# Block scores of a sparse-attention kernel as one F32R product over 128 rows per head, made of high and low parts

## The chip, the cores and the metric

The kernel runs on all 8 cores of one Trainium2 chip. Each core works on two of the 16 images and shares nothing with the others. The metric is the device time of the slowest core in microseconds, the median of several executions.

## The reference, cut to what matters

An image is normalised, goes through a small linear attention, then through four layers of block-sparse attention (with two small feed-forward parts among them), then through a mixture of experts. The change touches only the first step of the block-sparse attention, the scores of every token against the means of all blocks of four keys:

```python
q = (x @ Wq).reshape(b, s, H, DH).transpose(0, 2, 1, 3)      # H = 8 heads, DH = 32
kb = k.reshape(b, H, nb, C, DH)                              # nb = 256 blocks of C = 4 tokens
kc = kb.mean(3)
vc = vb.mean(3)
sc = jnp.einsum('bhsd,bhnd->bhsn', q, kc) * scale
cmask = blk_end[None, :] <= t[:, None]
pc = msoftmax(sc, cmask[None, None])
oc = jnp.einsum('bhsn,bhnd->bhsd', pc, vc)
sel_scores = jnp.where(not_own[None, None], pc, -1.0)
top_idx = jax.lax.top_k(sel_scores, NSEL - 1)[1]
```

The best other block is chosen from these scores, and its keys and values are gathered; so the scores need nearly full 32-bit accuracy, or another block is chosen.

## The kernel before

A core has 1024 tokens of each image. They are cut in two halves (`g` = 0, 1) of 128 blocks each; a **segment** is one half of one image in one layer, 16 in all (`SEGS`), in the order layer, image, half. A segment has four **tiles** of 128 tokens (`r` = 0 to 3), and a tile two **units** (`a` = 0, 1), each with four of the eight heads. So there are 128 units, eight to a segment, and unit 8k is the first of segment k. A unit of the first half scores against 128 blocks (narrow), one of the second half against 256 (wide).

Every engine runs one program in its own order, and semaphores tie them together. On TensorE the loop over units `s` does, in this order: projections of place 0, the scores of unit `s + 1`, the transposes of the exponentials `e` of unit `s`, place 1, the product with the block values, place 2, the gather of unit `s - 1`, the search for the first largest block (`hot`), place 3. In every unit VectorE takes the maximum of the scores, ScalarE the four exponentials (`e_tok`), VectorE marks the largest block, and GpSimd multiplies weights and values and keeps the gates.

The projections of the next segment are put in by the table `HEAD`: (unit relative to the segment's first, place) and the job. `ht` is the normalised input transposed, `qt 0` and `qt 1` are the queries of either group of four heads (512 tokens each, into `qT`, which lies in `big_a`), `kc` is the block means of the keys (`k_mean`), `qk n` and `vg n` are rows of queries, keys, values and gates.

Scores are full 32-bit products. A head has 32 rows of queries and keys, so `score_pair` has two heads at once on different quarters of the array, waits for the first pair (`first_pair`), and does the second pair. Two matmuls that add the mask (L1333) close them. One 32-bit matmul shows as two instructions in the profile.

SyncE's queue has one regular job in the loop: after the last `vg 3` or `qk 3` of segment k it copies the last keys and values of every partition one partition down (`kv_prev`, 127 partitions of 2 KB, L1046), and it waits for that copy before its next transfer:

```python
evacuated(sp, max([("qk", k, R - 1), ("vg", k, R - 1)], key=X_USE.get))
sp.dma_start(kv_prev[1:P, g], kv[0:P - 1, g, R - 1]).then_inc(prev_in, 16)
...
sp.wait_ge(prev_in, 16 * previous_loads(k + 1))
```

## Time and profile before

| what | before |
|---|---|
| median of 3 executions | 1139.66 us (1135.85 to 1140.91) |
| span of the profiled execution, slowest core | 1134.2 us (the other cores from 1125.8) |
| TensorE busy | 1052.4 us, 93% |
| VectorE busy | 872.6 us, 77% |
| ScalarE busy | 756.6 us, 67% |
| GpSimd busy | 681.0 us, 60% |
| share of the chain that ended last | TensorE 39%, VectorE 30%, ScalarE 15%, GpSimd 9% |
| DMA | 14.53 MB, 13 GB/s on average |

The span runs from the first to the last instruction of the core. The three executions' times lie 1.7 to 6.7 us above the profiled span; the median is 5.5 us above it. No time of the profiled execution other than its span is given.

### The profile page before, as it was taken

To read this page: it belongs to the slowest core of one execution; us is meant where nothing else is said; L and a number is where in the kernel's file an instruction comes from. 1 tells how busy PE (TensorE), PEld (TensorE's weight loads), DVE (VectorE), ACT (ScalarE), POOL (GpSimd) and SP (SyncE) were. 2 spreads that over 40 slices of the span, in tenths; PEclk is the share of its full clock that TensorE was granted. 3 is DMA by queue.
4 is the path that set the end of the run, shared out by engine and by line. 5 is a ranking of instruction groups with operands and counts; after the bars stand their busy time and mean duration, and the time that the engine had idled before them with its cause. 6 is when DMAs were issued, how large, how long until landed. Compare 5 with 4: busy or idle time off the path is not lost.

```text
span 1134.2 us, 22780 instructions; the slowest of 8 cores (1125.8 to 1134.2 us)
## 1 busy us (share of the span) xinstructions
PE 1052.4 (93%) x7524; PEld 729.8 (64%) x7524; DVE 872.6 (77%) x1801; ACT 756.6 (67%) x2365; POOL 681.0 (60%) x1072
## 2 busy tenths in 40 slices
PE   4988999999999999889998999999999998998898
PEld 2755566766676677567766676667666765665676
DVE  4363778797878887878877887888788876788786
ACT  2345687868786868667776777787768775864343
POOL 2112557586758684958676767685768677576310
PEclk9989999999999999999998999999999998998999
DMA  4000000000000000000000000000000000001000
GB/s 128 1 19 28 1 10 2 11 1 11 1 10 1 30 1 11 1 11 1 7 5 6 25 2 11 5 7 2 10 6 6 2 10 1 30 1 56 1 19 20
DMA packets 8034, 14.53 MB, mean 13 GB/s; under 512 B 1208, under 2 KB 3968, under 8 KB 7792
## 3 DMA queue, kind: packets, MB, share of 16 engines
q1 hardware_dynamic: 7920, 13.08, 3.6%
q8 instruction: 63, 1.03, 0.4%
q14 instruction: 51, 0.42, 0.1%
HBM read 6.80 MB, written 2.10 MB: 8 GB/s over the span
## 4 chain that ended last, share of the span: by engine, by line
PE 39%; DVE 30%; ACT 15%; POOL 9%; issue 7%; DMA 1%; SPq 0%; DVEq 0%; POOLq 0%; ACTq 0%
ACT e_tok L1136 7%; PE ps L1365 6%; DVE neg_max L1777 5%; PE ps L1326 4%; PE ps L1397 4%; DVE hot L1786 3%; DVE prod L1794 3%; DVE lg L1800 3%; DVE o_tok L1849 2%; POOL own_prod L1517 2%; DVE kv_part L1026 2%; ACT v_sel L1197 2%; PE ps L1412 2%; PE ps L1490 2%; DVE lg L1856 2%
## 5 line engine op out<-in xcount | busy, mean ns | idle before, releaser
L1136 ACT ACTIVATE e_tok<-ps,neg_max 128x128 f32<-128x128 f32 (+1 forms) x384 | 156.5, 423 | 102.8 <-DVE neg_max L1777 102.8
L1365 PE MATMUL ps<-kv_part,hot 128*128 128x256 f32 x1152 | 188.4, 306 | 0.0
L1365 PEld LDWEIGHTS ps<-kv_part,hot 128*128 128x128 f32 x1152 | 155.2, 190 | 18.2 <-issue 10.4
L1326 PE MATMUL ps<-k_mean,big_a 32*128 32x256 f32 (+1 forms) x1024 | 153.8, 376 | 4.0 <-ACT e_tok L1136 3.4
L1794 DVE TENSOR_TENSOR prod<-ps,qs 128x512 f32<-128x512 f32 x128 | 87.7, 685 | 81.9 <-ACT v_sel L1197 81.4
L999 POOL TENSOR_TENSOR terms<-v_sel,pt 128x512 f32<-128x512 f32 x126 | 146.9, 1226 | 4.9
L1849 DVE TENSOR_REDUCE o_tok<-terms 128x256 f32<-128x1792 f32 (+1 forms) x64 | 141.2, 2207 | 1.1 <-POOL terms L1553 1.1
L1786 DVE TENSOR_SCALAR hot<-e_blk,e_top 128x512 bf16<-128x512 f32 x192 | 100.9, 534 | 36.9 <-ACT e_blk L1073 34.4
L1073 ACT ACTIVATE e_blk<-ps 128x512 f32<-128x512 f32 x192 | 116.5, 633 | 18.2 <-PE ps L1397 17.1
L1397 PE MATMUL ps<-const,e_tok 128*128 128x128 f32 x768 | 123.9, 284 | 0.9 <-ACT hot L1073 0.3
L1326 PEld LDWEIGHTS ps<-k_mean,big_a 32*128 32x128 f32 x1024 | 77.2, 184 | 53.4 <-issue 41.0
L1073 ACT ACTIVATE hot<-ps 128x512 fp32r<-128x512 f32 x192 | 111.2, 626 | 0.0
L1517 POOL TENSOR_TENSOR own_prod<-qs,kv 128x256 f32<-128x256 f32 (+1 forms) x64 | 105.7, 1662 | 5.8 <-ACT kv L1073 5.8
L1397 PEld LDWEIGHTS ps<-const,e_tok 128*128 128x128 f32 x768 | 84.1, 141 | 37.3 <-ACT hot L1073 13.9
L1360 PE MATMUL ps<-kv,hot 128*128 128x256 f32 x384 | 102.9, 391 | 0.0
L1197 ACT ACTIVATE v_sel<-ps 128x512 f32<-128x512 f32 x128 | 79.3, 620 | 21.5 <-PE ps L1365 13.2
L1777 DVE TENSOR_REDUCE neg_max<-ps 128x4 f32<-128x512 f32 (+1 forms) x96 | 90.9, 947 | 0.8 <-PE ps L1333 0.7
L1800 DVE TENSOR_REDUCE lg<-prod 128x16 f32<-128x512 f32 x128 | 87.8, 686 | 4.4
L1562 POOL TENSOR_TENSOR terms<-kv,pt 128x256 f32<-128x256 f32 (+1 forms) x64 | 89.6, 1401 | 0.1
L1625 POOL TENSOR_TENSOR sums<-sums,gates 128x24 f32<-128x24 f32 x64 | 15.0, 235 | 112.7 <-DVE sums L1826 111.7
L1136 ACT ACTIVATE e_tok<-ps,neg_last 128x256 f32<-128x256 f32 (+1 forms) x128 | 52.1, 421 | 41.8 <-DVE neg_last L1777 41.8
L1136 ACT ACTIVATION_READ_ACCUMULATOR e_tok<-ps,neg_max 128x1 f32 x384 | 79.6, 207 | 0.0
(241 smaller groups left out, 2306.2 us busy)
## 6 DMA issues: line engine op xcount, KB each, us to landing
kv_prev<-kv SPq DMA_DIRECT2D x16, 254.0 KB
w<-nsa_w SPq DMA_DIRECT2D x1, 1050.0 KB
w<-nsa_w SPq DMA_DIRECT2D x2, 525.0 KB, 3.7
kv<-x SPq DMA_DIRECT2D x2, 512.0 KB, 7.0
x_store<-v_sel SPq DMA_DIRECT2D x2, 512.0 KB, 2.6
qs<-x_store SPq DMA_DIRECT2D x2, 512.0 KB, 3.2
own_prod<-moe_w SPq DMA_DIRECT2D x2, 512.0 KB, 4.8
out<-kv SPq DMA_DIRECT2D x4, 256.0 KB, 2.0
```

The lines of the kernel that those rows point to most:

```text
L999: return engine.tensor_tensor(terms[:, u // CH % 2, a * P:(a + 1) * P, 0:R].rearrange("p (h d) j -> p h j d", h=HC), v_sel[:, u % VSLOTS, ...
L1073: ins = nc.scalar.activation(dst, src, func, **kw)
L1136: nc.scalar.activation(e_tok[:, s % 2, h, 0:n], score(s, h), ACT.Exp, bias=max_of(s)[:, h:h + 1], accum_out=sums[:, t, 0, a * HC + h:a * H ...
L1326: last = nc.tensor.matmul(score(u, h), qT[rows, a, t * P:(t + 1) * P], k_mean[rows, seg // G % 2, a, 0:n], start=pair == 0, stop=False)
L1365: last = nc.tensor.matmul(dst, one, kv_part[:, c, part, a * HC + h, :], start=(c == 0 and part == 0), stop=(c == g and part == PARTS - 1))
L1397: last = nc.tensor.transpose(dst[:, h * P:(h + 1) * P], e_tok[:, s % 2, h, c * P:(c + 1) * P], ident)
L1517: nc.gpsimd.tensor_tensor(own_prod[:, slot:slot + n].rearrange("p j (h d) -> p j h d", h=H), q, keys, ALU.mult).then_inc(own_mul, 1)
L1777: nc.vector.tensor_reduce(max_of(u).rearrange("p (k b) -> p k b", k=PAIRS), scores(u), AX.X, ALU.max, negate=True).then_inc(negmax_ready, 1)
L1786: nc.vector.tensor_scalar(hot0[:, c, :], chunks(e_blk, u)[:, c, :], e_top[:, 0:1], None, ALU.is_ge).then_inc(hot0_ready, 1)
L1794: nc.vector.tensor_tensor(prod[:, u % 2], gathers[:, :, :, 0, :], q.unsqueeze(2).broadcast_to([P, HC, R, DH]), ALU.mult).then_inc(kdot_rea ...
L1800: nc.vector.tensor_reduce(lg[:, t, a * HC:(a + 1) * HC, R:2 * R], prod[:, u % 2], AX.X, ALU.add).then_inc(sel_ready, 1)
L1849: nc.vector.tensor_reduce(o_tok[:, r, :], terms[:, tile % 2, :, 0:terms_count(tile)], AX.X, ALU.add).then_inc(o_ready, 1)
```

## The change

- The queries and the block means are written twice by ScalarE: once as they are, and once rounded to F32R, the high part (`q_high`, which takes the half of `big_a` that is free, and `k_high`). GpSimd subtracts to get the low parts (`q_low`, `k_low`: `split_queries`, `split_keys`).
- SyncE's queue stores the high and low parts to DRAM (`q_store`, `k_store`) and loads them back so that one head's 32 rows stand four times in the 128 partitions: `q_stack` has high, low, high, low, and `k_stack` high, high, low, low. Then one F32R matmul over 128 rows gives all four partial products of a head.
- Per segment that is 2 stores of 512 KB and 4 x 4 loads of 128 KB for the queries (one set of four for each tile, two slots), 2 stores of 128 KB and 4 loads of 128 KB for the keys.
- The two units of the first tile (`FP32_UNITS`) are still scored the old way.
- In every unit all four heads' scores come ahead of all transposes. Before, a wide unit had transposes, pair, transposes, pair.
- `HEAD` has `ht`, `qt 0`, `qt 1` and `kc` one to three places earlier, and VectorE's `block_mean` one unit earlier.
- To make room, `VSLOTS` goes from 6 to 4, `PVSLOTS` from 4 to 2, and `prod` has one buffer.

```diff
-VSLOTS = 6
-PVSLOTS = 4
+VSLOTS = 4
+PVSLOTS = 2
+QSLOTS = 2
+STACK = P // DH
...
-        HEAD = (((-4, 3), "ht"), ((-3, 1), "qt 0"), ((-3, 2), "qt 1"), ((-2, 2), "kc"), ((-2, 2), "qk 0"),
+        HEAD = (((-4, 1), "ht"), ((-4, 3), "qt 0"), ((-3, 1), "qt 1"), ((-3, 2), "kc"), ((-2, 2), "qk 0"),
...
+                    def store_queries(k):
+                        sp.wait_ge(q_split, CH * (k + 1))
+                        for part, src in enumerate((q_high(k), q_low[:])):
+                            sp.dma_start(q_store[k % 2, part].rearrange("a p t -> p a t"), src).then_inc(q_stored, 16)
+
+                    def load_queries(tile):
+                        k, r = divmod(tile, R)
+                        if r == (k == 0):
+                            sp.wait_ge(q_stored, 32 * (k + 1))
+                        if tile >= QSLOTS:
+                            sp.wait_ge(s_ready, CH * (tile - QSLOTS + 1))
+                        for i in range(STACK):
+                            src = q_store[k % 2, i % 2].rearrange("a (h d) (r x) -> d (a h) r x", h=HC, r=R)[:, :, r, :]
+                            sp.dma_start(q_stack[i * DH:(i + 1) * DH, tile % QSLOTS].bitcast(F32), src).then_inc(q_loaded[tile % QSLOTS], 16)
+
+                    def move_keys(k):
+                        sp.wait_ge(k_split, k + 1)
+                        for part, src in enumerate((k_high[:].bitcast(F32), k_low[:])):
+                            sp.dma_start(k_store[k % 2, part].rearrange("a p n -> p a n"), src).then_inc(k_stored, 16)
+                        sp.wait_ge(k_stored, 32 * (k + 1))
...
+                        for i in range(STACK):
+                            src = k_store[k % 2, i // 2].rearrange("a (h d) n -> d (a h) n", h=HC)
+                            sp.dma_start(k_stack[i * DH:(i + 1) * DH, k_slot(k)].bitcast(F32), src).then_inc(k_loaded, 16)
...
                     for k in range(SEGS):
                         g = k % G
+                        store_queries(k)
+                        if k:
+                            load_queries(R * k)
+                        move_keys(k)
 
                         evacuated(sp, max([("qk", k, R - 1), ("vg", k, R - 1)], key=X_USE.get))
...
                         sp.wait_ge(prev_in, 16 * previous_loads(k + 1))
+                        for r in range(1, R):
+                            load_queries(R * k + r)
...
-                            out(key, qT[:, n, g * BANK:(g + 1) * BANK], bank, ACT.Copy, scale=SCALE)
+                            out(key, qT[:, n, g * BANK:(g + 1) * BANK], bank, ACT.Copy, last=False, scale=SCALE)
+                            out(key, q_high(seg)[:, n].bitcast(F32R), bank, ACT.Copy, scale=SCALE)
...
+                        pe.wait_ge(exp_ready, HC * u)
+                        if a == 0:
+                            pe.wait_ge(q_loaded[tile % QSLOTS], 16 * STACK * q_loads(tile))
+                        if r == (seg == 0) and a == 0:
+                            pe.wait_ge(k_loaded, 16 * STACK * (seg + 1))
+                        first = k_slot(seg) - g
+                        for h in range(HC):
+                            nc.tensor.matmul(score(u, h), q_stack[:, tile % QSLOTS, a * HC + h, :], k_stack[:, first:first + g + 1, a * HC + h, :],
+                                             start=h < 2, stop=False)
+                        mask_scores(u)
...
-                            if ahead and g == 0:
-                                score_pair(s + 1, 0)
+                            if ahead:
+                                make_scores(s + 1)
...
-                                if ahead:
-                                    score_pair(s + 1, c if g else 1)
...
+                        if r == 1 and ahead:
+                            split_queries(seg + 1)
                         if r < 2:
                             own_products(seg, [3 + r])
+                        if r == 1 and ahead:
+                            split_keys(seg + 1)
```

SyncE's queue before, at segments 0 and 1 (a row is a transfer as destination, source and size, with what it waits for):

```order
L1046 DMA kv_prev<-kv 127x512 [waits act_out]
L1046 DMA kv_prev<-kv 127x512 [waits act_out,prev_in]
L1048 DMA kv_prev<-kv 1x16x32
L1046 DMA kv_prev<-kv 127x512 [waits act_out,prev_in] x2
L1048 DMA kv_prev<-kv 1x16x32
```

SyncE's queue now, at segment 1, the queries' stores to the loads of the tile after next:

```order
L1076 DMA q_store<-big_a 128x2x512 [waits q_split]
L1076 DMA q_store<-q_low 128x2x512
L1087 DMA q_stack<-q_store 32x8x128 [waits s_ready,q_stored]
L1087 DMA q_stack<-q_store 32x8x128 x3
L1093 DMA k_store<-k_high 128x2x128 [waits k_split]
L1093 DMA k_store<-k_low 128x2x128
L1099 DMA k_stack<-k_store 32x8x128 [waits k_stored]
L1099 DMA k_stack<-k_store 32x8x128 x3
L1109 DMA kv_prev<-kv 127x512 [waits act_out]
L1111 DMA kv_prev<-kv 1x16x32
L1087 DMA q_stack<-q_store 32x8x128 [waits s_ready,prev_in]
L1087 DMA q_stack<-q_store 32x8x128 x3
```

The keys' copy for the first tile now stands behind the queries' transfers, `kv_prev` behind both, and the queries of a segment's second tile behind `kv_prev` and the wait for it (`prev_in`).

TensorE before, in the first wide unit, from the transposes of `e` to the mask:

```order
L1397 MATMUL ps<-const,e_tok 128x128 [waits exp_ready,act_out]
L1397 MATMUL ps<-const,e_tok 128x128 x3
L1326 MATMUL ps<-k_mean,big_a 128x256 [waits exp_ready,act_out]
L1326 MATMUL ps<-k_mean,big_a 128x256
L1397 MATMUL ps<-const,e_tok 128x128 [waits exp_ready,act_out]
L1397 MATMUL ps<-const,e_tok 128x128 x3
L1326 MATMUL ps<-k_mean,big_a 128x256 [waits first_pair]
L1326 MATMUL ps<-k_mean,big_a 128x256
L1333 MATMUL ps<-maskb,identb 128x2x128 x2
```

TensorE now, at the same place:

```order
L1422 MATMUL ps<-k_stack,q_stack 128x256 [waits exp_ready]
L1422 MATMUL ps<-k_stack,q_stack 128x256 x3
L1385 MATMUL ps<-maskb,identb 128x2x128 x2
L1482 MATMUL ps<-const,e_tok 128x128 [waits exp_ready,act_out]
L1482 MATMUL ps<-const,e_tok 128x128 x3
L1482 MATMUL ps<-const,e_tok 128x128 [waits exp_ready,act_out]
L1482 MATMUL ps<-const,e_tok 128x128 x3
```

Two pairs of heads between the transposes have become four single heads ahead of them; the first unit of a tile waits for `q_loaded` too, and that of a segment for `k_loaded`.

## Rows read from the trace of the kernel before

**Rows 1.** Busy time of each engine in two stretches, clock, DMA share, GB/s.

```profile
core 5: us, PE busy (x) PEld busy (x) DVE busy (x) ACT busy (x) POOL busy (x), PEclk, DMA share, GB/s
148.00:204.00 56.00, 54.99 (x441) 38.58 (x440) 46.77 (x79) 43.90 (x138) 38.38 (x57) 1.00 0.02 6
260.00:1020.00 760.00, 726.43 (x5522) 505.52 (x5521) 615.27 (x1108) 561.74 (x1822) 527.90 (x828) 0.99 0.02 8
```

**Rows 2.** The chain that ended last, segments 1 and 2: start us, us, what.

```profile
184.36 1.98 PE ps L1286 x16
186.34 1.90 PE ps L1365 x16
...
189.78 0.63 PE ps L1326 x4
...
205.36 0.42 PE ps L1326 x4
```

**Rows 3.** SyncE's queue in order of time: issues of `kv_prev`.

```profile
147.71 0.58 SPq L1046 DMA_DIRECT2D kv_prev<-kv  x1
...
208.16 0.61 SPq L1046 DMA_DIRECT2D kv_prev<-kv  x1
...
493.19 0.58 SPq L1046 DMA_DIRECT2D kv_prev<-kv  x1
```

**Rows 4.** TensorE in order of time: scores of units 10, 16, 18, 56, 58.

```profile
159.18 0.70 PE L1326 MATMUL ps<-k_mean,big_a 32*128 32x256 f32 x4
...
205.29 0.49 PE L1326 MATMUL ps<-k_mean,big_a 32*128 32x128 f32 x4
...
218.65 0.49 PE L1326 MATMUL ps<-k_mean,big_a 32*128 32x128 f32 x4
...
488.93 0.70 PE L1326 MATMUL ps<-k_mean,big_a 32*128 32x256 f32 x4
...
506.63 0.70 PE L1326 MATMUL ps<-k_mean,big_a 32*128 32x256 f32 x4
```

**Rows 5.** The same busy view around two transfers; the last column is GB/s.

```profile
149.00:155.00 6.00, 5.40 (x41) 3.46 (x44) 4.41 (x9) 5.25 (x20) 1.38 (x4) 1.00 0.07 20
155.00:160.00 5.00, 4.63 (x41) 3.05 (x34) 1.85 (x3) 4.63 (x18) 4.38 (x5) 1.00 0.07 26
160.00:161.00 1.00, 1.00 (x8) 0.53 (x7) 0.93 (x4) 1.00 (x4) 0.00 (x0) 1.00 0.03 10
...
1026.00:1028.00 2.00, 1.57 (x22) 1.06 (x22) 1.69 (x3) 1.81 (x6) 0.66 (x4) 1.00 1.01 264
```

**Rows 6.** DMA issues: count, KB each, median us from issue to landing.

```profile
x_store<-v_sel SPq DMA_DIRECT2D x2, 512.0 KB, 2.6
...
own_prod<-moe_w SPq DMA_DIRECT2D x2, 512.0 KB, 4.8
```

**Rows 7.** ScalarE in order of time: `qt 0` of segments 2 and 7.

```profile
192.85 0.60 ACT L1073 ACTIVATE big_a<-ps 128x512 f32<-128x512 f32 x1 [1.22 <-PE ps L1257]
...
473.77 0.60 ACT L1073 ACTIVATE big_a<-ps 128x512 f32<-128x512 f32 x1 [0.90 <-PE ps L1257]
```

**Rows 8.** Groups of instructions (busy us, mean ns, idle before), and one wait.

```profile
L999 POOL TENSOR_TENSOR terms<-v_sel,pt 128x512 f32<-128x512 f32 x126 | 146.9, 1226 | 4.9
...
L1517 POOL TENSOR_TENSOR own_prod<-qs,kv_prev 128x256 f32<-128x256 f32 x16 | 11.6, 726 | 10.4 <-DMA kv_prev<-kv 10.4
L1073 ACT ACTIVATE k_mean<-ps 128x256 f32<-128x256 f32 x16 | 6.5, 406 | 0.4 <-PE ps L1261 0.4
...
POOL sums L1625 <- DVE sums L1826: 111.7, 35, 9.0
```

**Rows 9.** GpSimd's block term of tile 4, and ScalarE's `pv_out` of tile 6.

```profile
187.39 0.68 POOL L1553 TENSOR_TENSOR terms<-pv_out,inverse 128x256 f32<-128x256 f32 x1
...
197.82 0.41 ACT L1073 ACTIVATE pv_out<-ps 128x256 f32<-128x256 f32 x1
```

**Rows 10.** Busy view around a pause of TensorE; PEclk is the third column from the end.

```profile
66.00:69.00 3.00, 0.06 (x1) 0.00 (x0) 2.90 (x6) 2.31 (x8) 0.00 (x0) 0.72 0.01 3
69.00:77.00 8.00, 7.82 (x34) 7.30 (x35) 5.98 (x15) 3.58 (x7) 3.06 (x3) 0.50 0.01 2
```

More of the change, by code:

```diff
@@ L71, in build @@
 def build(nc, x, constants, tri, iota8, nsa_w, ffn_w, conv_wq, conv_wp, conv_wkv, conv_bn,
-          moe_w1, moe_w2, moe_rw, moe_b1, moe_b2, x1_store, out):
+          moe_w1, moe_w2, moe_rw, moe_b1, moe_b2, x1_store, q_store, k_store, out):
     ctx = ExitStack()
@@ L198, in build @@
         kv_prev = sb("kv_prev", [P, G, 2, HD])
-        k_mean = sb("k_mean", [P, 2, CH, NBLK])
+        k_mean = sb("k_mean", [P, CH, P])
+        k_high = sb("k_high", [P, CH, P], F32R)
+        k_low = sb("k_low", [P, CH, P])
+        q_low = sb("q_low", [P, CH, BANK])
+        q_stack = sb("q_stack", [P, QSLOTS, H, P], F32R)
+        k_stack = sb("k_stack", [P, 2 * G, H, P], F32R)
         TERMS = 2 * R + 1
@@ L670, in build @@
         first_pair = sem("first_pair")
+        q_split = sem("q_split")
+        k_split = sem("k_split")
+        q_stored = sem("q_stored")
+        k_stored = sem("k_stored")
+        q_loaded = [sem(f"q{n}_loaded") for n in range(QSLOTS)]
+        k_loaded = sem("k_loaded")
         gates_ready = sem("gates_ready")
@@ L1337, in score_pairs, with mask_scores @@
-                    def score_pairs(u):
-                        for pair in range(PAIRS):
-                            score_pair(u, pair)
+                    def mask_scores(u):
+                        g = unit(u)[1]
+                        for b in range(2):
+                            masked = ps[:, b, :].rearrange("p (k x) -> p k x", k=PAIRS)[:, :, g * P:(g + 1) * P]
+                            last = nc.tensor.matmul(masked, identb[:], maskb[:, 0:PAIRS * P].rearrange("p (k x) -> p k x", k=PAIRS),
+                                                    start=False, stop=True)
+                        last.then_inc(s_ready, 1)
@@ new lines, in first_scores @@
+                    def first_scores(u):
+                        seg, g, r, a, t = unit(u)
+                        evacuated(pe, ("qt", seg, a))
+                        evacuated(pe, ("kc", seg, 0))
+                        if u:
+                            pe.wait_ge(exp_ready, HC * u)
+                        for pair in range(PAIRS):
+                            if pair:
+                                pe.wait_ge(first_pair, u + 1)
+                            for h in range(2 * pair, 2 * pair + 2):
+                                rows = slice(h * DH, (h + 1) * DH)
+                                last = nc.tensor.matmul(score(u, h), qT[rows, a, t * P:(t + 1) * P], k_mean[rows, a, :],
+                                                        start=pair == 0, stop=False)
+                            if pair == 0:
+                                last.then_inc(first_pair, 1)
+                        mask_scores(u)
@@ new lines, in make_scores @@
+                    def make_scores(u):
+                        if u < FP32_UNITS:
+                            first_scores(u)
+                            return
+                        seg, g, r, a, t = unit(u)
+                        tile = u // CH
+                        pe.wait_ge(exp_ready, HC * u)
+                        if a == 0:
[6 more added lines that the diff above has]
+                                             start=h < 2, stop=False)
+                        mask_scores(u)
@@ L1995, in _ @@
                             add_terms((s - 5) // CH)
-                        if q == 5 and ahead is not None:
+                        if q == 4 and ahead is not None:
                             block_mean(ahead)
```

74 lines of the change are left out of this document (42 added, 32 removed).

## The prediction

> **What bounds the kernel now.** I read the busy table first, then the busy view by stretches, then the chain. In the loop TensorE is busy 54.99 of 56 us in segment 1 and 726.43 of 760 us later, VectorE 615, ScalarE 562, GpSimd 528 [rows 1]. The chain that ended last runs through TensorE for whole units there, matmul group after matmul group [rows 2], though over the whole span it has only 39% of it. So the reader should see an engine that hardly ever waits: a microsecond that its work loses is worth nearly a microsecond, and a microsecond in which it is made to wait costs all of one.
>
> **What the scores cost, before and after.** The chain has a pair of wide heads at 0.63 us and a pair of narrow ones at 0.42 [rows 2]: 1.26 and 0.84 us for a unit's four heads. F32R over 128 rows and 256 columns is already in the kernel: the gather has 16 of them in 1.90 us, 0.119 each [rows 2]. Four make 0.475 us. A wide unit gives back 0.785 us, and 64 of them 50 us. For F32R with 128 columns there is no row. At best it costs as much as the wide one: (0.84 - 0.475) x 62 = 23 us gained. At worst it goes like full 32-bit products, 16 instructions, that is 8 products, in 1.98 us [rows 2]: 0.248 each, 0.99 for four, and 62 units lose 9. I take the middle, 7 us, since neither row is nearer. That is 57 us of TensorE's work. Its idle share is 4% in these stretches, but the other engines' chains are not far below, so I count 80%: **-45 us**. The ends are 22 (the chain's 39%) and 80 us (all of it, narrow at best).
>
> **What the other engines get.** Per segment GpSimd has two subtractions of 128x512 and one of 128x256: 2 x 1.23 + 0.73 = 3.2 us by the nearest products [rows 8], 51 us in all. ScalarE has two more copies of 0.60 [rows 7] and one of 0.41 [rows 8], 1.6 us a segment. GpSimd waits 111.7 us for VectorE's sums [rows 8], and ScalarE is at 74% [rows 1]; that covers both, and I set them at nothing. Without the cover they are 16 x 4.8 = 77 us. The fewer slots: `pv_out` of tile 6 is written at 197.82, and the block term of tile 4, which now must be done, began at 187.39 [rows 9]. Ten microseconds of slack, against GpSimd's 3.2: nothing. `block_mean` and `prod` change their place or their buffer on an engine that is at 81% and are nothing too. The scores' place ahead of both transposes lets the maximum start about 0.6 us earlier and the transposes 0.5 us later; also nothing on an engine that is always busy.
>
> **What SyncE's queue does to it.** This decides the case. TensorE waits in its program for two transfers that have just begun.
>
> *A segment's second tile.* Its queries are loaded only after the wait for `kv_prev`. That copy is issued at 147.71 [rows 3] and moves at 20 to 26 GB/s from 149 to about 161 [rows 5]: 6 x 20 + 5 x 26 + 10 = 260 KB, which is its size. So it takes 13.3 us from issue to landing. Before, nobody cared. Then four loads of 128 KB are issued, 0.6 us each by the issues of [rows 3], in runs of 512 bytes. The expert weights have such runs and move at 264 GB/s [rows 5], 1 MB in 4.8 us [rows 6]. For half of that: 1.8 us until the fourth issue, 1.2 to start and half of 2 us for what is left, 3.9 us. Together 17.2 us after `kv_prev`'s issue. The scores that need them begin 11.5 us after it in segment 1 (159.18 - 147.71), 10.5 in segment 2 and 13.4 in segment 7 [rows 3, 4], less 0.6 for faster scores on the way. I take 10.4 for nine segments, and 12.2 for the six that have feed-forward work beside them: 9 x 6.8 + 6 x 5.0 = 91 us. In segment 0 `kv_prev` also stands behind the queries' and keys' first transfers, and I take 16 us. **+107 us.** The ends: 4 us a stall (64) and 9 (144).
>
> *A segment's first tile.* `qt 1` now has `qt 0`'s old place, whose copy ends at 193.45 in segment 2 [rows 7]. From there: the second copy 0.6; the subtraction 1.25; the stores, 2.6 us for the first 512 KB [rows 6] and 1.9 for the second at 264 GB/s, 4.5; four issues of the query loads, 2.4; the keys' two stores behind them, 1.2 to issue and 1.8 to land, 3.0; the keys' four loads 3.9. Sum 15.7 us. The scores of unit 16 begin at 205.29 [rows 4], 11.8 us after that copy, and 1.6 earlier with two faster wide units: a stall of 5.5 us. In segment 7 they begin 14.6 us after it (488.93 - 474.37 [rows 4, 7]), less 0.7: 1.8. I take 6 for nine segments and 3 for six: **+72 us**. The ends: 1 us a stall (15) and 9 (135).
>
> By the Trainium skill's page "DMA: Bandwidth & Descriptors", section "Anatomy of one DMA", a transfer takes about 2.0 us and bytes over 436 GB/s; 512 KB would be an estimated 3.2 us where the rows give me 3.9, and with it both sums together would be some 25 us less. That the copy of 127 partitions runs at 26 and not 264 GB/s agrees with that page's section "Why a DMA increments its semaphore by 16 and not by 1": the number of engines must divide the partition count, and 127 is prime, so one engine moves it all.
>
> *The clock.* Between 66 and 69 us TensorE works 0.06 of 3 us, and in the next 8 us, when it is busy, its granted clock is 0.50, the lower of its two levels, 1.2 GHz [rows 10]. Eight microseconds of this cost up to 4, and some of it falls into the pause itself, so up to 3.5 us. The new stalls are two to seven microseconds long, up to 31 of them. I take 14 of them at 2.5 us: **+35 us**; the ends are 0 and 31 x 3.5 = 108.
>
> After a stall the other engines have caught up, so that some of TensorE's old waits, 34 us in 260 to 1020, are gone: **-10 us**.
>
> **The sum**, from the span: 1134.2 - 45 + 107 + 72 + 35 - 10 = 1293 us. The median of the three runs lies 5.5 us above the span, so 1298 us.
>
> **The rivals.**
> - *The keys are in time, and only the second tile's queries are late.* For it speaks that the first tile's chain is made of seven pieces that I sized from others' rows, and in the feed-forward segments it is late by less than 2 to 3 us. Then 1134 - 45 + 107 + 15 = 1211, and 1217 us as a median.
> - *Every stall slows the clock, and the transfers are slower than I think*, since each of eight cores moves some 60 MB more (16 segments of 3.75 MB) than the 14.5 of before. 1293 + 73 (all 31 dips) + 40 (1.3 us more for each stall) = 1406, about 1410 us. The Trainium skill's "TensorE: Matmul & The Clock Gate", section "HAM oscillation — how this bites in real kernels", describes just this, a kernel in which each wait for a transfer is followed by work at the half clock. For it speaks [rows 10]; against it, that a stall of 2 us is a small part of a pause.
> - *It comes out faster: neither load is late.* One mechanism would do: the second tile's loads land within 11 us of `kv_prev`'s issue, that is the copy takes 7 us, not 13.3. Then the 57 us of matmul work stay, 1134 - 57 = 1077, 1083 us. With all 31 stalls it turns at 57 / 31 = 1.8 us a stall. Against it stands that the copy is unchanged and fills [rows 5] for 11 us.
> - *The change does not do what it says:* the narrow F32R product costs as much as full precision. It takes 16 us off the gain and decides nothing.
>
> **How the numbers follow.** The forecast has 0.60, keys in time 0.15, all dips 0.15, faster 0.05, and 0.05 for costs near the gain, so that the time hardly moves or rises a little. Half a per cent is what a measurement of this kernel can tell from no change. Faster 0.05, within 0.5% 0.02, slower 0.93. The range of 8 in 10 goes from just under the case with keys in time to the one with all dips: 1200 to 1405 us.
>
> **What would show it.** In the profile after: score matmuls of 128 rows at about 0.12 us each when wide; TensorE idle ahead of the scores of unit 8k + 2, and ahead of those of unit 8k, ended by DMA `q_stack` and `k_stack`, 5 to 7 and 2 to 6 us each, seen from SyncE's queue as waits for `kv_prev` and for `k_store`; PEclk below 9 in many slices; TensorE's share of the span at 75 to 80%. GpSimd's subtractions at 1.2 us with no one waiting for them. The prediction is wrong if TensorE stands nowhere for `q_stack`, or if the stalls end on GpSimd's split. It is wrong in size if a stall is 2 or 10 us.

## The result and the profile after

| | before | after |
|---|---|---|
| median, measured side by side | 1140.29 us (1135.85 to 1142.04) | 1435.07 us (1428.88 to 1445.03) |
| ratio | | 1.257, 95% interval 1.2515 to 1.2625 |
| span of the profiled execution | 1134.2 us | 1429.0 us |

In some executions the cores of one die have a lower granted clock than the others and the time is longer; the ratios, here and below, leave these out, the medians do not.

The change makes the kernel a quarter slower. The predicted time was 1298 us with a range of 1200 to 1405, so the sign was right, the size 137 us short, and the measured time lies above the range.

The head of the page of the changed kernel: the span, the busy time of each engine, TensorE's busy share and granted clock in 40 slices, and the shares of the chain that ended last by engine and by line.

```profile
span 1429.0 us, 22503 instructions; the slowest of 8 cores (1408.9 to 1429.0 us)
PE 1055.9 (74%) x7020; PEld 789.2 (55%) x7020; DVE 874.9 (61%) x1801; ACT 782.8 (55%) x2413; POOL 732.0 (51%) x1120
PE   5975667756967597867777696849685977678898
PEclk9897788887979698878888798979886889889899
DMA 29%; PE 25%; DVE 20%; POOL 9%; SPq 6%; issue 5%; ACT 5%; POOLq 0%; DVEq 0%; ACTq 0%
DMA kv_prev<-kv 14%; DMA q_store<-q_low 4%; DMA q_stack<-q_store 4%; PE ps L1482 3%; PE ps L1445 3%; DMA k_store<-k_low 3%; SPq L1087 3%; DMA k_stack<-k_store 3%; PE ps L1422 3%; POOL q_low L1639 3%; DVE neg_max L1882 3%; DVE hot L1891 2%; DVE kv_part L1056 2%; PE ps L1573 2%; DVE lg L1907 2%
```

VectorE did the same work in a span a quarter longer (874.9 us busy, 872.6 before). ScalarE has 26 us more to do, its second copies, and GpSimd 51 us more, the subtractions. TensorE has fewer instructions and the same busy time: part of it ran at the lower clock. DMA, 1% of the chain before, is now its largest part with 29%, and half of that is `kv_prev`.

What TensorE waited for (us in total, times, longest), then what SyncE's queue waited for:

```profile
PE ps L1422 <- DMA q_stack<-q_store: 111.2, 16, 18.5
PE ps L1422 <- DMA k_stack<-k_store: 95.1, 15, 10.9
PE ps L1495 <- ACT e_blk L1138: 52.0, 82, 1.1
...
SPq L1087 <- DMA kv_prev<-kv: 169.5, 16, 12.6
SPq L1087 <- DMA q_store<-q_low: 49.5, 15, 4.9
```

The first two rows are the predicted stalls, in the predicted number: one for a segment's second tile, one for its first. The third was not predicted: before, TensorE was idle 0.8 us in all ahead of that product.

SyncE's queue in segment 1, in order of time (start us, us of issuing, what):

```profile
152.56 0.38 SPq L1076 DMA_DIRECT2D q_store<-big_a  x1
...
156.78 1.80 SPq L1087 DMA_DIRECT2D q_stack<-q_store  x4
...
161.62 1.79 SPq L1099 DMA_DIRECT2D k_stack<-k_store  x4
171.07 0.63 SPq L1109 DMA_DIRECT2D kv_prev<-kv  x1
171.75 4.06 SPq L1111 DMA_DIRECT2D kv_prev<-kv  x1
184.33 3.74 SPq L1087 DMA_DIRECT2D q_stack<-q_store  x8
```

And TensorE at the same time; the idle time before a row and what ended it stand in brackets:

```profile
167.11 1.19 PE L1422 MATMUL ps<-k_stack,q_stack 128*128 128x256 f32 x4 [8.72 <-DMA k_stack<-k_store]
...
190.14 1.19 PE L1422 MATMUL ps<-k_stack,q_stack 128*128 128x256 f32 x4 [7.69 <-DMA q_stack<-q_store]
```

Here the reader sees both chains. The keys' loads are issued from 161.62 to 163.4 and TensorE goes on at 167.11. `kv_prev` is issued at 171.07, the queue goes on at 184.33, 13.26 us later, and TensorE at 190.14: 19 us from issue to scores where I had 17.2.

The stretch of the loop, then three stretches: around a stall of a first tile, ahead of one of a second tile, and in it (length; busy time of PE, PEld, DVE, ACT, POOL; granted clock, DMA share, GB/s):

```profile
92.00:1315.00 1223.00, 886.96 (x6143) 670.78 (x6144) 741.79 (x1342) 707.04 (x2276) 679.97 (x1039) 0.84 0.19 57
...
150.00:170.00 20.00, 9.33 (x42) 6.86 (x39) 6.45 (x17) 5.46 (x20) 11.29 (x17) 0.50 0.37 118
170.00:182.00 12.00, 9.94 (x77) 7.08 (x76) 7.58 (x11) 9.46 (x39) 4.66 (x8) 0.98 0.06 19
182.00:190.00 8.00, 0.45 (x2) 0.00 (x1) 1.84 (x4) 1.93 (x7) 4.35 (x8) 0.63 0.45 115
```

The clock's mean is 0.84 over the loop and exactly its lower level, 1.2 GHz, from 150 to 170 us. That stretch begins 8 us before the stall in it, while TensorE still works, so the stall did not bring the clock down; the next one did, from 0.98 ahead of it to 0.63 in it. In the same view of the whole trace the clock was 0.50 to 0.53 in the 3 us behind 29 of the 31 stalls, which are 2.2 to 18.5 us long. In the 3 us ahead of all 16 stalls for the second tile it was 1.00, but ahead of 11 of the 15 for the first tile it was already lower. If a stretch is at one of the two levels, 0.84 means 0.32 of 1223 us, some 390 us, at the lower one. For the loop of before I give the same row here, since the experiments are read against it:

```profile
92.00:1020.00 928.00, 882.18 (x6655) 611.01 (x6656) 742.38 (x1354) 683.25 (x2232) 630.88 (x991) 0.99 0.03 8
```

### The profile page after: what moved, and what is told of

It is laid out like the page before. It is cut to its first block, busy times and chain, and to the rows that moved or that the text cites. A ratio compares the mean times of both kernels' runs of the same rounds, so it can differ in the third digit from the quotient of the medians.

```text
span 1429.0 us, 22503 instructions; the slowest of 8 cores (1408.9 to 1429.0 us)
## 1 busy us (share of the span) xinstructions
PE 1055.9 (74%) x7020; PEld 789.2 (55%) x7020; DVE 874.9 (61%) x1801; ACT 782.8 (55%) x2413; POOL 732.0 (51%) x1120
## 4 chain that ended last, share of the span: by engine, by line
DMA 29%; PE 25%; DVE 20%; POOL 9%; SPq 6%; issue 5%; ACT 5%; POOLq 0%; DVEq 0%; ACTq 0%
DMA kv_prev<-kv 14%; DMA q_store<-q_low 4%; DMA q_stack<-q_store 4%; PE ps L1482 3%; PE ps L1445 3%; DMA k_store<-k_low 3%; SPq L1087 3%; DMA k_stack<-k_store 3%; PE ps L1422 3%; POOL q_low L1639 3%; DVE neg_max L1882 3%; DVE hot L1891 2%; DVE kv_part L1056 2%; PE ps L1573 2%; DVE lg L1907 2%
## 5 line engine op out<-in xcount | busy, mean ns | idle before, releaser
L1422 PE MATMUL ps<-k_stack,q_stack 128*128 128x256 f32 (+1 forms) x504 | 106.5, 341 | 207.7 <-DMA q_stack<-q_store 111.2
L1422 PEld LDWEIGHTS ps<-k_stack,q_stack 128*128 128x128 f32 x504 | 81.9, 225 | 234.6 <-issue 227.7
L1450 PE MATMUL ps<-kv_part,hot 128*128 128x256 f32 x1152 | 195.2, 314 | 0.0
L1450 PEld LDWEIGHTS ps<-kv_part,hot 128*128 128x128 f32 x1152 | 163.8, 200 | 15.1 <-issue 6.3
L1029 POOL TENSOR_TENSOR terms<-v_sel,pt 128x512 f32<-128x512 f32 x126 | 153.2, 1280 | 4.9 <-POOL pt L1758 0.2
L1445 PE MATMUL ps<-kv,hot 128*128 128x256 f32 x384 | 121.1, 445 | 0.0
L1495 PE MATMUL ps<-e_blk,vc 128*32 128x128 f32 x1536 | 77.6, 310 | 53.0 <-ACT e_blk L1138 52.0
L1138 ACT ACTIVATE hot<-ps 128x512 fp32r<-128x512 f32 x192 | 111.7, 631 | 0.0
L1482 PEld LDWEIGHTS ps<-const,e_tok 128*128 128x128 f32 x768 | 106.6, 163 | 6.5 <-ACT hot L1138 3.1
L1495 PEld LDWEIGHTS ps<-e_blk,vc 128*32 128x32 f32 x1536 | 38.1, 118 | 103.3 <-ACT e_blk L1138 98.6
L1507 PE MATMUL ps<-hot,trib 128*128 128x512 bf16 x192 | 75.4, 393 | 21.9 <-DVE hot L1891 21.7
```

Of the source, the lines that this page charges most:

```text
L1029: return engine.tensor_tensor(terms[:, u // CH % 2, a * P:(a + 1) * P, 0:R].rearrange("p (h d) j -> p h j d", h=HC), v_sel[:, u % VSLOTS, ...
L1138: ins = nc.scalar.activation(dst, src, func, **kw)
L1422: nc.tensor.matmul(score(u, h), q_stack[:, tile % QSLOTS, a * HC + h, :], k_stack[:, first:first + g + 1, a * HC + h, :], start=h < 2, sto ...
L1445: last = nc.tensor.matmul(dst, one.bitcast(F32), kv[:, c, :, :, (a * HC + h) * DH:(a * HC + h + 1) * DH].rearrange("p j k d -> p (j k) d") ...
L1450: last = nc.tensor.matmul(dst, one, kv_part[:, c, part, a * HC + h, :], start=(c == 0 and part == 0), stop=(c == g and part == PARTS - 1))
L1482: last = nc.tensor.transpose(dst[:, h * P:(h + 1) * P], e_tok[:, s % 2, h, c * P:(c + 1) * P], ident)
```

## The experiments

The time of each is given as a median with its ratio to the kernel before on the same chip and the 95% interval. To add them up I take each ratio times 1140 us, since the kernel before itself moved between 1136 and 1141 from one set of runs to another.

### The second tile's queries ahead of `kv_prev` (tile_ahead)

```diff
                         move_keys(k)
+                        load_queries(R * k + 1)
...
-                        for r in range(1, R):
+                        for r in range(2, R):
```

> The changed kernel, but the queries of a segment's second tile are loaded before kv_prev is copied, not after the wait for that copy. The theory of the stalls: the 111 us in which TensorE waits for q_stack (16 waits) go, and with them about half of the stretches at the half clock, so 1435 falls to about 1275 us; the 95 us of waits for k_stack stay. The rival: the loads themselves are the limit, so that the wait only moves to the next tile or to the keys, and the time stays above 1390 us.

Measured: 1291.01 us, ratio 1.1354 (1.1313 to 1.1396). That is 0.122 less than the changed kernel, 139 us. Its waits and its loop:

```profile
PE ps L1423 <- DMA k_stack<-k_store: 95.3, 15, 9.9
PE ps L1423 <- DMA q_stack<-q_store: 7.5, 2, 4.6
...
92.00:1180.00 1088.00, 847.78 (x6153) 642.39 (x6152) 749.32 (x1337) 706.33 (x2286) 686.05 (x1042) 0.89 0.22 64
```

The theory held, at 1291 us against the expected 1275. The wait for `q_stack` goes from 111.2 to 7.5 us, the keys' wait stays, and the clock goes from 0.84 to 0.89. So 104 us of waiting, and some 35 us around it, hang on one position in SyncE's queue.

### `kv_prev` in two pieces (prev_split)

```diff
-                        sp.dma_start(kv_prev[1:P, g], kv[0:P - 1, g, R - 1]).then_inc(prev_in, 16)
+                        sp.dma_start(kv_prev[1:113, g], kv[0:112, g, R - 1]).then_inc(prev_in, 16)
+                        sp.dma_start(kv_prev[113:P, g], kv[112:P - 1, g, R - 1]).then_inc(prev_in, 16)
```

> The changed kernel, with kv_prev copied as 112 and 15 partitions in two transfers in place of one of 127. Its place in SyncE's queue stays. If the copy's length is that of one DMA engine doing all 127 rows, it lands in under 4 us, not 13, the q_stack stalls fall from 111 us to under 30, and 1435 falls to 1290 to 1310, like tile_ahead. If the length has another cause, it stays above 1400.

Measured: 1306.78 us, ratio 1.1452 (1.1374 to 1.153), 0.112 or 127 us less than the changed kernel, with all transfers in their old order. The issues of segment 1, the transfers (count, KB, median us from issue to landing), and the keys' wait:

```profile
162.32 0.56 SPq L1109 DMA_DIRECT2D kv_prev<-kv  x1
...
163.81 0.55 SPq L1112 DMA_DIRECT2D kv_prev<-kv  x1
165.59 17.56 SPq L1087 DMA_DIRECT2D q_stack<-q_store  x12
...
kv_prev<-kv SPq DMA_DIRECT2D x16, 224.0 KB, 2.5
kv_prev<-kv SPq DMA_DIRECT2D x16, 30.0 KB, 2.2
...
PE ps L1423 <- DMA k_stack<-k_store: 111.4, 15, 10.8
...
PE ps L1423 <- DMA q_stack<-q_store: 9.0, 1, 9.0
```

112 partitions take 2.5 us and 15 take 2.2, where 127 in one transfer took 13. The waits for `q_stack` fall from 111.2 to 9.0 us, as expected; those for `k_stack` rise from 95.1 to 111.4. This shows what was only argued: the slow copy is a matter of its partition count. The Trainium skill's "DMA: Bandwidth & Descriptors", section "Why a DMA increments its semaphore by 16 and not by 1", has the number of engines divide the partition count; the trace agrees, with 2.5 and 2.2 us for 112 and 15 partitions against 13.3 for 127, a prime number.

### TensorE kept busy in the stalls (filled)

```diff
                         pe.wait_ge(exp_ready, HC * u)
+                        if a == 0 and r < 2:
+                            keep_warm(ps[:, 0, :], 26 if r else 16)
```

`keep_warm` is the kernel's own helper: matmuls of 512 columns whose result is overwritten.

> The changed kernel, with 16 matmuls of 512 columns that nobody reads ahead of a segment's first wait for k_stack and 26 ahead of that for its second tile's q_stack, some 3.5 and 5.6 us of work inside stalls that are there anyway. The theory of the clock: the stalls keep their length, but the stretches at the half clock (399 us of the span, TensorE busy in 245 of them) nearly go; half of 245 less what before had is about 105 us, so 1435 falls to about 1330 us. The rival: the half clock mostly falls into waiting, and the time stays within 20 us of 1435.

Measured: 1385.48 us, ratio 1.2136 (1.2079 to 1.2192), 0.043 or 49 us less than the changed kernel.

```profile
PE ps L1424 <- DMA k_stack<-k_store: 32.6, 13, 5.1
PE ps L1424 <- DMA q_stack<-q_store: 20.0, 11, 6.4
...
92.00:1290.00 1198.00, 996.90 (x6907) 700.43 (x6906) 759.14 (x1359) 713.72 (x2303) 690.46 (x1065) 0.94 0.20 59
```

The transfers are as late as before; what is left of the waits is only what the fillers don't fill, and the clock goes from 0.84 to 0.94. So at least 49 us are due to the clock alone, about half of the 105 expected and more than the rival's 20. It is a lower bound: 0.94 is not 0.99, and where a filler is longer than its stall it costs time itself. The Trainium skill's "TensorE: Matmul & The Clock Gate", section "HAM oscillation — how this bites in real kernels", describes work at the half clock behind each wait for a transfer. The changed kernel's trace agrees, with 0.50 to 0.53 behind 29 of its 31 stalls.

### Only the new order, in the kernel before (order_only)

```diff
-                            if ahead and g == 0:
-                                score_pair(s + 1, 0)
+                            if ahead:
+                                score_pairs(s + 1)
                             for c in range(g + 1):
...
-                                if ahead:
-                                    score_pair(s + 1, c if g else 1)
```

> The kernel before with one part of the change alone: in every unit both pairs of the next unit's scores stand ahead of all transposes; product, transfers and splits are those of before. The theory of the order: the product with the block values now follows its transposes at once and waits for ScalarE's copy of them, 52 us in the changed kernel, so 1140 rises by 30 to 55 us. The rival, which the prediction had: nothing, within 6 us of 1140.

Measured: 1239.1 us, ratio 1.0887 (1.0852 to 1.0922), 101 us slower than before without any F32R product or transfer. The prediction had set the order at nothing, and the 30 to 55 us expected here were too few as well.

```profile
PE ps L1410 <- ACT e_blk L1073: 56.2, 86, 0.8
...
92.00:1120.00 1028.00, 900.43 (x6616) 631.62 (x6614) 772.98 (x1347) 685.72 (x2226) 622.91 (x988) 0.96 0.02 7
...
746.29 1.05 PE L1326 MATMUL ps<-k_mean,big_a 32*128 32x128 f32 x8
```

Between the transposes of `e` and the product with the block values (L1410) ScalarE has to copy the transposes to `e_blk`. Before, the second pair of scores stood there and covered that copy. With all scores ahead of the transposes TensorE waits for it in 86 of some 128 units, 0.65 us each. The last row has both pairs of a narrow unit back to back; the mask behind them starts 0.98 us after them (at 747.27), where two pairs apart take 2 x 0.42 [rows 2]: the wait for `first_pair` was covered by transposes too. How the rest of the 101 us divides between that, the lower clock (0.96) and the later maximum of the unit after was not separated.

### The order of before, in the changed kernel (interleaved)

```diff
-                            if ahead:
-                                make_scores(s + 1)
+                            if ahead and g == 0:
+                                make_scores(s + 1, [0])
                             for c in range(g + 1):
...
+                                if ahead:
+                                    make_scores(s + 1, [c if g else 1])
```

> The changed kernel with the order of before: two heads' scores ahead of or between the transposes, two behind them, so that they and the mask lie between a unit's last transposes and the product that needs ScalarE's copy of them. The theory of the order, as order_only gave it (1136 to 1239 us, 56 us of waits for e_blk and 78 us more at the half clock): the waits for e_blk, 52 us, go and the half clock shrinks, and 1435 falls by 60 to 100 us, to 1335 to 1375. The rival: beside the stalls the order hardly counts, since TensorE waits anyway, and it stays above 1410 us.

Measured: 1387.73 us, ratio 1.2154 (1.2018 to 1.2289), 0.042 or 47 us less than the changed kernel.

```profile
PE ps L1499 <- ACT e_blk L1138: 21.4, 46, 0.9
```

The transfers' waits stay (118.2 and 93.2 us, 16 and 15 times); that for `e_blk` goes from 52.0 to 21.4: 31 of the 47 us are seen as that one wait. The gain lies between the 60 to 100 us expected and the rival's 25 at most.

### Nothing moved after segment 0 (no_transfers, nt_interleaved)

```diff
-                        store_queries(k)
-                        if k:
-                            load_queries(R * k)
-                        move_keys(k)
+                        if k == 0:
+                            store_queries(0)
+                            move_keys(0)
...
-                        for r in range(1, R):
-                            load_queries(R * k + r)
+                        if k == 0:
+                            load_queries(1)
+                            load_queries(2)
```

Both kernels score every unit from segment 0 on with the queries and keys of that segment; the rest is computed. `nt_interleaved` has the edit of `interleaved` as well.

> The changed kernel, but queries and keys are stored and loaded once, in segment 0, and every later score is made from those; so all later scores are of segment 0's queries and keys, and the output is not the reference's. ScalarE's second copies, GpSimd's subtractions, the F32R product and the order stay. The theory: without stalls and dips what is left is the gain of the product, 57 to 80 us, less the order's 30 to 52: 1095 to 1130 us. The rival: ScalarE's and GpSimd's added work or the fewer slots also cost, and it is at 1140 us or above.

> As no_transfers (everything moved once in segment 0, later scores are of those, so the output is not the reference's), with the order of before. This is the change's product with the added copies and subtractions but without transfers and without the order. The theory: the product's gain shows, 1212 falls by some 100 us to 1100 to 1120, under the 1136 of before. The rival: the copies, subtractions and fewer slots eat the gain, and it is at 1136 us or above.

Measured: 1212.81 us, ratio 1.0661 (1.0617 to 1.0706), and 1188.59 us, ratio 1.0427 (1.0347 to 1.0507). Both are as the rivals had it: the 1095 to 1130 and 1100 to 1120 us expected were wrong. So without transfers of queries and keys after segment 0, and with the order of before, the kernel still is slower than before, also when one wait of 25.5 us in segment 0 is taken off. The transfers cost 0.173 with the old order (interleaved less nt_interleaved), and with that one wait 222 us. The order costs 27 us here.

The same 40 us of a wide segment, before and in `nt_interleaved`, and three waits of the latter over its whole span:

```profile
743.00:783.00 40.00, 39.95 (x327) 27.68 (x331) 35.62 (x61) 30.73 (x89) 28.86 (x45) 1.00 0.01 2
```

```profile
788.00:828.00 40.00, 36.67 (x316) 28.28 (x317) 36.17 (x62) 32.93 (x95) 32.18 (x48) 1.00 0.01 2
DVE inverse L1948 <- POOL sums L1729: 76.3, 28, 7.8
...
PE ps L1500 <- ACT e_blk L1139: 38.2, 72, 0.9
...
PE ps L1424 <- DMA q_stack<-q_store: 25.5, 1, 25.5
```

From the end of unit 88's scores to that of unit 96's it is 60.4 us before (729.7 to 790.1) and 60.0 us here (774.3 to 834.3). TensorE has lost 3.3 of 40 us of work and next to nothing has become shorter: it waits instead, and the longest of its waits in all is that for ScalarE's copy, 38.2 us. VectorE's wait for the gates' sums, 35.6 us in 23 times before, is 76.3 here.

### No subtractions on GpSimd (nt_no_split)

`nt_interleaved` without `split_queries(seg + 1)` and `split_keys(seg + 1)`, so the low parts are not computed either after segment 0.

```diff
-                        if r == 1 and ahead:
-                            split_queries(seg + 1)
...
-                        if r == 1 and ahead:
-                            split_keys(seg + 1)
```

> As nt_interleaved (everything moved once in segment 0, so the output is not the reference's), and GpSimd's subtractions are left out after segment 0. If the splits are hidden, as the prediction had it, it stays within 8 us of nt_interleaved's 1188. If they stand in the way, since in segments with feed-forward work GpSimd's gate, behind the split, is waited for (VectorE waits 76 us for it against 36 before), it falls by 15 to 30 us, to 1160 to 1173; the one wait of 26 us in segment 0 remains.

Measured: 1153.49 us, ratio 1.0153 (1.0135 to 1.0171), 0.027 or 31 us less than `nt_interleaved`, and 28 us when each kernel's one wait in segment 0 is left out. So the splits stand in the way, and a little more than the 15 to 30 us expected. The wait for the sums is nearly back to the 35.6 us of before:

```profile
DVE inverse L1944 <- POOL sums L1729: 41.6, 23, 4.7
...
PE ps L1424 <- DMA q_stack<-q_store: 22.6, 1, 22.6
```

Why, is seen in GpSimd's row of operations at the end of segment 6 of `nt_interleaved`:

```profile
514.81 2.50 POOL L1644 TENSOR_TENSOR q_low<-big_a 128x512 f32<-128x512 f32 x2
...
519.58 0.72 POOL L1652 TENSOR_TENSOR k_low<-k_mean,k_high 128x256 f32<-128x256 f32 x1
520.26 0.23 POOL L1729 TENSOR_TENSOR sums<-sums,gates 128x24 f32<-128x24 f32 x1
```

The subtractions stand ahead of the gates' sums, 3.2 us of them, and VectorE is waiting for these sums, 7.7 us here. 56.2 us of subtractions (44.6 for the queries, 11.6 for the keys) on an engine that was idle 40% of the time cost 28 to 31 us.

### Cheaper scores alone (cheap_pair)

The kernel before, in which the second pair of heads gets the mask's bf16 product in place of its scores; the scores of these two heads are left out.

```diff
+                            if pair:
+                                last = nc.tensor.matmul(score(u, h), identb[:], maskb[:, 0:n], start=False, stop=False)
+                                continue
                             last = nc.tensor.matmul(score(u, h), qT[rows, a, t * P:(t + 1) * P], ...
```

> The kernel before, with the second pair of heads scored by bf16 matmuls of two constants in place of its own 32-bit product, so that two heads of each unit have wrong scores. It takes about 46 us of TensorE's work away (a wide pair from 0.63 to 0.22 us, a narrow one from 0.42 to 0.11) and changes nothing else. The prediction's reading, TensorE bounds the loop and 80% of its savings reach the time: 1137 falls to about 1100. The rival, which nt_interleaved suggests (a plain wide segment took 60.0 us against 60.4 of before): TensorE's busy time is not the bound, the units are set by the chain of maximum, exponentials, transposes and copies, and it falls by 15 us at most.

Measured: 1129.86 us, ratio 0.994 (0.9919 to 0.9962), 7 us less than before. Its busy times, then TensorE's product with the block values in the kernel before and in this one, with the idle time ahead of it:

```profile
PE 1010.2 (90%) x7268; PEld 722.3 (64%) x7268; DVE 872.9 (77%) x1801; ACT 756.1 (67%) x2365; POOL 679.2 (60%) x1072
```

```profile
L1412 PE MATMUL ps<-e_blk,vc 128*32 128x128 f32 x1536 | 69.2, 283 | 0.8 <-ACT e_blk L1073 0.4
```

```profile
L1415 PE MATMUL ps<-e_blk,vc 128*32 128x128 f32 x1536 | 70.3, 286 | 26.4 <-ACT e_blk L1073 26.4
```

TensorE has 42 us less to do than the 1052.4 of before, and 7 of them reach the time. Neither DMA nor another order nor work added to GpSimd is in this run: about one sixth of what the scores lose is gained. 26 us of the rest come back as one wait, for ScalarE's copy to `e_blk`: the second pair stands between the transposes and the product that needs their copy, and had covered it. So the one sixth holds for work taken away at this place. The clock takes a little too: over the loop its mean is 0.98 here and 0.99 before. The first pair, which stands ahead of the last transposes, was not made cheaper by itself, and what its work is worth stays open. The missing scores change which block is chosen; the other engines' busy times are the same within 2 us.

### The small edits alone (scaffold)

The kernel before with `VSLOTS` 4, `PVSLOTS` 2, one `prod`, the new `HEAD` and the earlier `block_mean`.

```diff
-VSLOTS = 6
-PVSLOTS = 4
+VSLOTS = 4
+PVSLOTS = 2
...
-        HEAD = (((-4, 3), "ht"), ((-3, 1), "qt 0"), ((-3, 2), "qt 1"), ((-2, 2), "kc"), ((-2, 2), "qk 0"),
+        HEAD = (((-4, 1), "ht"), ((-4, 3), "qt 0"), ((-3, 1), "qt 1"), ((-3, 2), "kc"), ((-2, 2), "qk 0"),
```

> The kernel before with what the change rearranges around the product, and no product, copy, split or transfer: four slots for the values, two for the block products, one prod buffer, and ht, qt, kc and block_mean earlier. If these are free, as the prediction had it, it is within 6 us of 1137. If they are part of nt_interleaved's excess (its first score of a wide segment comes 1.5 us, and of a narrow one 2.7 us later than before), it is 10 to 30 us slower.

Measured: 1146.24 us, ratio 1.0071 (1.0049 to 1.0092): 8 us, small and real, between the two expectations (6 at most, or 10 to 30).

### All loads as early as the queue allows, in two orders (all_early, scores_last)

Both have the edit of `tile_ahead` and store the keys ahead of the loads of the queries; `all_early` has the order of before, `scores_last` has all scores behind both transposes.

```diff
                         store_queries(k)
+                        store_keys(k)
                         if k:
                             load_queries(R * k)
-                        move_keys(k)
+                        load_keys(k)
+                        load_queries(R * k + 1)
```

> The changed kernel with the order of before, the second tile's queries loaded ahead of kv_prev, and the keys' stores issued ahead of the first tile's query loads, so that both loads run while the other store lands. The theory: the q_stack stalls (111 us) go, the k_stack stalls (95 us) fall to about half, the e_blk waits (54 us) go, and most of the half clock with them: 1435 - 144 (as tile_ahead gave) - 80 - 60 is about 1150 us. The rival: the keys' chain is set by GpSimd's split and not by SyncE's order, the k_stack stalls stay at 80 us or more, and it is above 1180 us.

> As all_early, but all four heads' scores and the mask stand behind all transposes of the unit. If the price of the order is only the missing cover for ScalarE's copy of the transposes, this covers it more fully (0.5 us of scores and 0.3 of mask) and is as fast as all_early or up to 15 us faster. If VectorE's maximum and the exponentials behind it set the pace instead, they start later and it is 10 to 40 us slower than all_early.

Measured: 1234.86 us, ratio 1.0813 (1.0708 to 1.0918), and 1234.33 us, ratio 1.0847 (1.0728 to 1.0966). They can't be told apart. `scores_last` has 24.1 us of waits for `e_blk` and `all_early` 30.2, so more scores between transposes and product cover little more; no run has these early loads with all scores ahead of the transposes, so what the order is worth here is not shown. The stalls that are left in `all_early`, beside 9.6 us for `q_stack`:

```profile
PE ps L1428 <- DMA k_stack<-k_store: 58.3, 14, 7.2
```

The keys still are late by 4 us a segment. The time is 85 us above the expected 1150 and above the rival's 1180 too, though the stalls went the way of the theory, from 95.1 to 58.3: that sum took 80 us for these stalls and 60 for the order, and beside the 139 of `tile_ahead` this run leaves 61 for both. These are the fastest versions of the changed kernel that compute all of it, and 8% slower than the kernel before. Only `cheap_pair` beats that one, by 0.6%, and it leaves out work.

## Why the prediction was right in its sign and wrong in its size

The step that failed is the reading that TensorE alone sets the time of the loop, with the other engines' work hidden behind it. By it the prediction took 80% of TensorE's saved work as gain, and set the order of the scores and GpSimd's split at nothing; the fewer slots and the earlier `HEAD` and `block_mean` it set at nothing too. The runs show 13 us of gain in place of 45, and 47, 28 and 8 us in place of nothing: 115 of the missing 137 us. Some 18 more are the transfers, which cost 222 us where the sum had 107 + 72 + 35 - 10 = 204.

**Stalls, right in place and number, one too small.** TensorE waits at the two places named, 16 and 15 times, ended by the transfers named. The second tile's were to be 107 us and are 111.2. The first tile's were to be 72 and are 95.1. From the end of `qt 1`'s first copy to the scores I had 15.7 us; in segments 1 to 4 it is 21.7, 19.8, 22.3 and 15.4 (the copies end at 145.4, 226.8, 300.2 and 383.0 us). In segment 1 the piece that was missing is seen: GpSimd is busy with other work and begins the two subtractions at 149.41, 4 us after that copy.

```profile
149.41 3.12 POOL L1639 TENSOR_TENSOR q_low<-big_a 128x512 f32<-128x512 f32 x2
```

Undoing the one cause of the second tile's stalls, the queue's order or the copy of 127 partitions, takes away 139 or 127 us. The prediction's figure from the Trainium skill's "DMA: Bandwidth & Descriptors", section "Anatomy of one DMA", is one for transfers that GpSimd issues, and these are SyncE's. By it 128 KB would take an estimated 2.3 us and 512 KB an estimated 3.2; here the loads of 128 KB took a median of 2.5 to 2.7 us and the stores of 512 KB 2.9 and 3.8.

**Clock, too low.** I had 14 dips and 35 us, with ends at 0 and 108. The half clock stands behind 29 of the 31 stalls, and `filled` shows at least 49 us. In this the rival with a dip at every stall was right, and its 1410 us came nearest, by luck in part: the transfers as a whole cost only 18 us more than the sum had, and most of the missing 137 come from elsewhere. The stalls (206 us) and the clock (49) are more than the 222, so, as far as the pairs can be compared, some of them took the place of other waits, where I had 10 us.

**TensorE's saved work, 13 us where 45 stood.** The prediction said of TensorE that "a microsecond that its work loses is worth nearly a microsecond", and: "I count 80%". The work itself was saved, and more than I thought. Before, a wide pair took 0.63 us and a narrow one 0.42 [rows 2]; in `nt_interleaved` a wide pair:

```profile
782.21 0.48 PE L1424 MATMUL ps<-k_stack,q_stack 128*128 128x256 f32 x2
782.53 0.39 PE L1386 MATMUL ps<-maskb,identb 128*128 128x256 bf16 x2
```

and four narrow heads in the changed kernel:

```profile
711.89 0.63 PE L1422 MATMUL ps<-k_stack,q_stack 128*128 128x128 f32 x4 [2.15 <-DMA k_stack<-k_store]
712.37 0.39 PE L1385 MATMUL ps<-maskb,identb 128*128 128x256 bf16 x2
```

By the starts that is 0.32 us a wide pair and 0.48 for four narrow heads: 64 x 0.62 + 62 x 0.36 = 62 us, against my 57: a wide head takes 0.16 us where I had 0.12, and a narrow one 0.12, the lowest of what I had allowed. But `cheap_pair` gives 7 of 42 us to the time, and the row of kernels from `scaffold` (1.0071) to `nt_no_split` (1.0153, less its one wait of 22.6 us in segment 0, which is 0.0198) gives -13 us for product and ScalarE's copies together, which were not taken apart. This takes the one wait to cost just its length; with the 25.5 us of `nt_interleaved` it would be -16. TensorE's 96% [rows 1] was not a bound that stands alone: its matmuls filled the time in which ScalarE copied their results, and when they became shorter that time came up as waits, 26.4 us in `cheap_pair` and 38.2 in `nt_interleaved` where it was 0.8 before. The low end of that term, 22 us by the chain's 39%, came nearer, and is still above both.

**GpSimd's split, set at nothing: 28 us.** The time on the engine was near (45.0 us for the queries, 1.43 us each where I had 1.23, and 11.6 for the keys, 57 in all where I had 51). The cover was not there: that GpSimd waited 111.7 us in all [rows 8] says nothing about the one moment at which it now does 3.2 us of work with the gates' sums, and so VectorE, behind it. The sum's own end, 77 us with no cover for the splits and ScalarE's copies, was too high.

**The order, set at nothing: 47 us**, 27 without the transfers' stalls, and 101 in the kernel before, where only part of it was taken apart. I asked what the scores' new place makes late, and not what their old place had covered: ScalarE's copy to `e_blk`.

**The slots and `HEAD`, set at nothing: 8 us.** Which of these edits it is, is open.

The sum as measured, each step by a pair of kernels: 1140 + 8 (scaffold) - 13 (product and copies) + 28 (split) + 222 (all transfers: 139 for the second tile's queries, as `tile_ahead` gave with the new order, 83 for the rest) + 47 (order) = 1432, against 1435. That it closes is no proof, since each kernel of the row starts where the one before ended, and the steps are not independent, as the order's three prices show: this is one path through them and not the only one. The 83 us were not taken apart; the waits for the keys, 95 us, are more than that by themselves.

## What to carry to other kernels

A busy share of 96% is a bound only until the work gets shorter: make the engine's work cheaper in one throwaway run, at the place where the change would and with nothing else changed, before building on that. Ask of each instruction that moves what it had been covering at its old place, and of each one that is added which waiting engine's operation stands next behind it. Look for the slow transfer in a queue (here 13 us, harmless for want of anything behind it) before putting others behind it.

## What the runs showed of the hardware

- A copy of 127 partitions of 2 KB holds its queue 13.3 us; 112 and 15 partitions take 2.5 and 2.2 us. The one-row transfer issued right behind the copy takes 4.0 to 4.4 us to issue in seven segments of the changed kernel and 0.66 in one; behind the two pieces it takes 0.55 to 0.56.
- F32R with 128 rows: 0.16 us a head with 256 columns and 0.12 with 128, by the starts above. The narrow product does not fall back to the price of full precision, which is 0.21 a head with 128 columns and 32 rows (a pair in 0.42).
- The granted clock was 0.50 to 0.53 in the 3 us behind 29 of 31 waits of TensorE for a transfer. Its mean over the loop was 0.99 before and 0.84 with these waits; with matmuls in them it rose to 0.94. These waits are not all of it: `order_only`, which has none of them, is at 0.96.
